# Chunk attention: outputs two tiles behind the weighing, and the last output behind the local projection

### What is the reference?

```python
xn = _layernorm(x)
s = chunk_attention(xn)             # 16 heads of 8, chunks of 64
g = _silu(experts(xn))
x = x + s * g
xn = _layernorm(x)
s = causal_attention(xn)            # 16 heads of 64
g = _silu(local_transformer(xn))    # shift_token, qkv, l2norm, rotary, window 64, two layers
x = x + s * g

# chunk_step, per chunk of 64 tokens, with the memory M that the chunks before left
scores = jnp.where(mask, -jnp.inf, jnp.einsum('bhid,bhjd->bhij', qi, ki) * scale)
attn_out = jnp.einsum('bhij,bhjd->bhid', jax.nn.softmax(scores), vi)
chunk_out = attn_out + 0.1 * jnp.einsum('bhid,bhde->bhie', qi, M)
```

### What was edited?

Tile t is now followed by the output rows and the projection of tile t - 2 instead of t - 1, with the copies and the adds in step. The first keys of the second sequence are spread before GpSimd waits for the memory, the output of tile 0 goes into the middle of the memory's chain, the weights of tile 3 are softened after the output of tile 1, and 24 matmuls that keep the clock are left out. Behind the last tile the local projection of queries and keys waits for the first low part alone and comes ahead of the output rows of tile 7; the cosines come ahead of the last add and of the second sequence's variances.

```diff
--- before.py
+++ after.py
@@ -63,7 +63,7 @@
 W1V = DH2 + 1
 RING = 4
 
-WARM_UPS = (46, 8, 24, 24)
+WARM_UPS = (46, 8, 24)
 
 PAIR_STEPS = (0, 1, 2, 3, 4, 5, 6, 7)
 QK_SCALE = 8.0
@@ -871,11 +871,12 @@
             e.wait_ge(m["c_scores_done"], t - 1)
             spread_keys(e, m, t).then_inc(z["chunk_kbd_ready"], 1)
 
+        keys(NT)
         e.wait_ge(z["chunk_mem0_ready"], 1)
-        keys(NT)
+        keys(NT + 1)
         spread_memory(e, m, 1).then_inc(z["chunk_mem1_ready"], 1)
         spread_values(e, m, 1).then_inc(z["chunk_spread1_ready"], 1)
-        for t in range(NT + 1, TT):
+        for t in range(NT + 2, TT):
             keys(t)
         for i, (name, raw) in enumerate(z2):
             e.wait_ge(z["chunk_z2_high"], i + 1)
@@ -930,7 +931,7 @@
             if t and t + 2 < TT:
                 scores(t + 2)
             if t >= 2:
-                output_rows(t - 1)
+                output_rows(t - 2)
             e.wait_ge(z["chunk_pT_ready"], 2 * (t + 1))
             if t >= 1:
                 e.wait_ge(z["chunk_o_ready"], t)
@@ -943,23 +944,21 @@
                                    m["pT0"][:, hp, rows], m["vbd"][:, s, 2 * n + c, 2 * hp:2 * hp + 2, :].rearrange("p h d -> p (h d)"),
                                    start=True, stop=True)
             ins.then_inc(z["chunk_o_done"], 1)
-            if t == 1:
-                keep_clock(e, m, 5, WARM_UPS[3])
-                output_rows(0)
-            if t >= 1:
-                project(t - 1)
-
+            if t >= 2:
+                project(t - 2)
 
         e.wait_ge(z["chunk_n_ready"], 1)
         turned_shifted(e, m, z, 0, 7)
         turned_normed(e, m, z, 0, 6)
-        output_rows(TT - 1)
-        project(TT - 1)
-
-        e.wait_ge(z["chunk_nT_low"], 2)
+        output_rows(TT - 2)
+        project(TT - 2)
+        e.wait_ge(z["chunk_nT_low"], 1)
         for x in range(2):
             project_local(e, m, z, 0, x, LOCAL_BANK + x)
+        output_rows(TT - 1)
+        e.wait_ge(z["chunk_nT_low"], 2)
         project_pair(e, m, f, 0)
+        project(TT - 1)
         e.wait_ge(z["raw_ready"], 1)
         e.wait_ge(z["square_ready"], 1)
         project_local(e, m, z, 0, 2, LOCAL_BANK)
@@ -984,9 +983,11 @@
                     e.wait_ge(z["chunk_o_done"], t)
                 e.activation(m["pT0"][:, 4 * b:4 * b + 4, :].rearrange("p h i -> p (h i)"), m["bank"][:, 2 + b, :], ACT.Copy
                              ).then_inc(z["chunk_pT_ready"], 1)
-            if t >= 1:
-                copy_out(t - 1)
-            if t + 2 < TT:
+            if t >= 2:
+                copy_out(t - 2)
+            if t == 2:
+                exps(3)
+            if t != 1 and t + 2 < TT:
                 exps(t + 2)
             if t in (4, 5):
 
@@ -995,8 +996,9 @@
                 e.activation(m[name + "H"][:], raw, ACT.Copy).then_inc(z["chunk_z2_high"], 1)
         shifted_rows_high(e, m, z, 0, 7)
         normed_high(e, m, z, 0, 6)
+        copy_out(TT - 2)
+        take_qk(e, m, z, 0)
         copy_out(TT - 1)
-        take_qk(e, m, z, 0)
         e.wait_ge(z["proj_done"], 3)
         take_values(e, m, z, 0)
 
@@ -1042,22 +1044,26 @@
             link(e.tensor_tensor(prod, m["starts"][:, :, c, :].unsqueeze(2).broadcast_to((P, NB, DH0, R0)),
                                  steps[:, c % 2, :, c // 2], ALU.mult))
             link(e.tensor_reduce(m["starts"][:, :, c + 1, DH0:R0], prod, AX.X, ALU.add))
-        output(0)
+            if c == NT:
+                output(0)
         spread_memory(e, m, 0).then_inc(z["chunk_mem0_ready"], 1)
-        for t in range(1, TT):
+        output(1)
+        soften(3)
+        for t in range(2, TT):
             if t + 2 < TT:
                 soften(t + 2)
             output(t)
-            add(t - 1)
+            add(t - 2)
             if t == NT + 1:
                 twice_variances(e, m, z, link, 0)
             if t == NT + 2:
                 twice_normed(e, m, z, link, 0)
         shifted_rows_low(e, m, z, 0, 7)
         normed_low(e, m, z, 0, 6)
+        add(TT - 2)
+        cosines(e, m, z, link, 0, 0)
         add(TT - 1)
         twice_variances(e, m, z, link, 1)
-        cosines(e, m, z, link, 0, 0)
 
 FIRST_KEYS, LAST_KEYS = (0, 1), (2, 3)
 PAIRS = NB * NHP
```

### What does the profiler show before the change?

How to read it: one execution, slowest core, us unless ns; L and a number is a source line. 1 busy time by engine, 2 the same in 40 slices (tenths; PEclk the granted TensorE clock), 3 DMA queues, 4 the chain that set the end, 5 groups by cost and what they waited for, 6 DMA issues and landing times.

```text
span 572.9 us, 12552 instructions; the slowest of 8 cores (566.9 to 572.9 us)
## 1 busy us (share of the span) xinstructions
PE 519.5 (91%) x4856; PEld 419.0 (73%) x4880; DVE 466.0 (81%) x866; ACT 353.1 (62%) x838; POOL 230.6 (40%) x159
## 2 busy tenths in 40 slices
PE   7979799999968987699999989889899999989796
PEld 7869799999956675366776656668766767666686
DVE  5999999999999787988888966568888888866353
ACT  3837676767542555577777666657387678746342
POOL 1015376342252645546554420426554455501111
PEclk8979899999997998899999999999999999989899
DMA  6992100000002000000000002000100000000001
GB/s 193 211 304 96 46 21 1 2 1 2 2 1 84 12 1 9 20 20 20 20 20 20 2 20 84 2 0 12 28 10 20 20 21 20 20 2 1 1 1 37
DMA packets 13404, 20.18 MB, mean 35 GB/s; under 512 B 3097, under 2 KB 8610, under 8 KB 13346
## 3 DMA queue, kind: packets, MB, share of 16 engines
q1 hardware_dynamic: 13346, 19.38, 12.3%
HBM read 13.81 MB, written 0.52 MB: 25 GB/s over the span
## 4 chain that ended last, share of the span: by engine, by line
PE 41%; DVE 13%; ACT 8%; issue 6%; POOL 1%; ACTq 0%; DVEq 0%; POOLq 0%
PE bank L1345 6%; PE bank L1076 6%; PE bank L740 4%; ACT early L1508 4%; PE bank L1774 3%; PE bank L1375 2%; PE bank L1348 2%; PE bank L732 2%; PE bank L1417 2%; PE bank L1331 2%; DVE nmax L1652 2%; PE bank L1394 2%; PE bank L1362 1%; PE bank L1782 1%; PE bank L1094 1%
## 5 line engine op out<-in xcount | busy, mean ns | idle before, releaser
L1508 ACT ACTIVATE early<-bank,nmax 128x512 f32<-128x512 f32 (+3 forms) x128 | 66.2, 525 | 79.6 <-PE bank L1076 40.0
L624 PE MATMUL bank<-w,turned 128*128 128x128 f32 x576 | 73.6, 283 | 3.1 <-issue 3.1
L624 PEld LDWEIGHTS bank<-w,turned 128*128 128x128 f32 x576 | 70.6, 199 | 4.2 <-issue 3.2
L1652 DVE TENSOR_REDUCE nmax<-bank 128x2 f32<-128x1024 f32 (+1 forms) x64 | 51.2, 821 | 26.4 <-PE bank L1348 26.2
L472 ACT ACTIVATE turned<-bank,b 128x256 f32<-128x256 f32 x144 | 56.6, 480 | 22.0 <-PE bank L611 22.0
L765 POOL TENSOR_TENSOR work<-work,sint 128x512 f32<-128x512 f32 x28 | 37.2, 1344 | 74.6 <-ACT work L750 74.6
L113 POOL TENSOR_TENSOR nrm<-nrm,minus_half 128x16 f32<-128x16 f32 x16 | 58.9, 3684 | 4.5 <-DVE nrm L774 3.2
L565 POOL TENSOR_TENSOR acc<-acc,ys 128x256 f32<-128x256 f32 x32 | 26.9, 841 | 59.8 <-ACT ys L482 59.6
L1605 POOL TENSOR_TENSOR early<-v,rsum 128x512 f32<-128x512 f32 x16 | 27.2, 1701 | 54.5 <-DVE rsum L1659 54.5
L611 PE MATMUL bank<-xH,w1H 128*128 128x256 f32 x144 | 43.7, 304 | 0.0
L1076 PE MATMUL bank<-early 128*64 128x512 f32 (+3 forms) x256 | 41.5, 445 | 0.4 <-DVE kL L106 0.4
(11 more groups left out here) (290 smaller groups left out, 1470.0 us busy)
## 6 DMA issues: line engine op xcount, KB each, us to landing
v2s<-v SPq DMA_DIRECT2D x30, 130.0 KB, 2.3
w_raw<-in_w SPq DMA_DIRECT2D x3, 768.0 KB, 10.2
w<-in_w SPq DMA_DIRECT2D x3, 768.0 KB, 7.9
early<-early SPq DMA_DIRECT2D x8, 128.0 KB, 3.1
wqkv_raw<-in_wqkv SPq DMA_DIRECT2D x1, 768.0 KB, 5.5
turned<-in_wqkv SPq DMA_DIRECT2D x1, 768.0 KB, 4.8
x<-in_x SPq DMA_DIRECT2D x2, 256.0 KB, 4.0
woT<-in_woT SPq DMA_DIRECT2D x1, 512.0 KB, 9.4
```

Of the source, the lines that this page charges most:

```text
L624: ins = e.matmul(m["bank"][:, 4 + i % 2, n * P:(n + 1) * P], m["hact"][:, i % 2, f, n * P:(n + 1) * P], m["w2"][:, x, f, :], start=(f == 0 ...
L1508: ins = e.activation(m["p1"][:, h, KOFF[k]:KOFF[k] + KLEN[k]], m["bank"][:, FS + h, AT[k]:AT[k] + KLEN[k]], ACT.Exp, bias=m["nmax"][:, p % ...
L1652: ins = e.tensor_reduce(m["nmax"][:, p % 2, k, :], m["bank"][:, FS:FS + 2, AT[k]:AT[k] + KLEN[k]], AX.X, ALU.max, negate=True)
```

### How long did it take before?

| what | us |
|---|---|
| time, median of 3 (lowest to highest) | 575.43 (573.46 to 575.92) |
| the profiled execution: its time | 574.72 |
| its span on the slowest core | 572.9 |
| TensorE matmul busy | 519.5 (91%) |
| VectorE busy | 466.0 (81%) |
| ScalarE busy | 353.1 (62%) |
| GpSimd busy | 230.6 (40%) |
| chunk stage, first turning of weights to the local projection | 172.3 to 218.6 |
| granted TensorE clock, as a share of full speed: 178 to 187 us, 187 to 213, 218 to 222 | 0.81, 1.00, 0.61 |

### What did the forecast say?

TensorE was taken to set a tile's pace, with GpSimd's in-order work delaying the stage's end. From 575.4 us, less 4.3 at the start, plus 6.7 at the end and 1.0 for the clock: 578.8 us, range 573.8 to 582.0.

### What happened to the run time?

About level: a run takes 0.24% more time than it did.

The changed kernel takes 576.85 us in the median of 22 runs, the kernel before 575.11 us: a ratio of 1.0024, 95% interval 1.0015 to 1.0033. It is slower by 1.4 us (0.0024 of 575.1), a little, but beyond the interval.

The account below looks back on a forecast made before the run.

Parts of the forecast that it names:

- GpSimd's list: End of the chunk stage: variance power ahead of rotation and norms' power makes unit queries and keys 6.7 us later.
- The main mechanism: Chunk stage: tiles start earlier, gaining 4.3 us, but late second-sequence variances hold up GpSimd at the end, losing 6.7 us.
- the clock's 1.0 us: TensorE, idle while unit queries and keys are late: idle stretches end at the lower clock, adding 1 us.
- the step from the rows of one core to the time of the slowest of eight: Whole kernel: shifts read from timeline rows were added directly to the kernel's time, 575.4 us, giving 578.8.
- The start: First chunk tiles: tile 3 turned 4.7 us earlier, at an estimated 187.3, about 4.3 us lasting to the normed rows.
- The projection: End of the chunk stage: local projection starts 0.7 us earlier, no longer waiting for the second low part.

### Why was the prediction right in its direction and wrong in its size?

The prediction was 578.8 us, 3.4 us above the kernel before; measured were 1.4 us. It was the sum of three terms: 4.3 us gained at the start of the chunk tiles, 6.7 us lost at the end of the stage because the power of the second sequence's variances comes late and heads GpSimd's list, and 1.0 us lost to TensorE's clock. The main mechanism and the direction were right. Two steps failed: the clock's 1.0 us, which did not come on top, and the step from the rows of one core to the time of the slowest of eight.

The main cause of the outcome is GpSimd's order, and it was shown. The changed kernel computes the cosines, then the last add, then the second sequence's variances; GpSimd waits for these variances before it rotates and takes the norms' power. With the changed kernel's GpSimd order put right (rotation and norms first) the time was 570.7 and 571.2 us against 574.4 to 576.0 us of the kernel before, and the first unit queries and keys came 5.5 us earlier than in the changed kernel. With the new order of the end alone, and the tiles as before, the kernel was 0.92% slower. So, if the two parts add up, the start of the tiles is worth about 0.7%, and the end of the stage takes that and 0.24% more.

Point by point:

- The start: tile 3 was to be turned 4.7 us earlier and 4.3 us was to last to the normed rows. Counted from the first turning of weights, as are the marks below, it was turned 5.0 us earlier; 3.9 us lasted to tile 4 and to the turning of the normed rows (38.2 us behind the first turning, 42.1 before). What was missed is TensorE's wait of 1.06 us for the sum of tile 0, which took 1.20 us on VectorE instead of 0.29 beside GpSimd's spreading of keys. Leaving out the 24 clock-keeping matmuls alone brought the projection 1.1 us earlier and the time 1.8 us down.
- The projection was to start another 0.7 us earlier, and did. But its matmuls also ran at the full clock (0.40 instead of 0.63 us each), so the norms' sums came 5.4 us earlier, not 5.0.
- GpSimd's list: the order of its steps came as forecast, and its lengths nearly. From the norms' sums to the unit queries and keys the way became 6.8 us longer, where the prediction's numbers make 7.4 (5.0 gained and then 2.4 behind). The norms' power took 2.89 us in the trace instead of the 3.3 taken, and the cosines 3.3 instead of 3.65. With the new order of the end alone the unit queries and keys came 5.75 us later, not 6.7. The kernel before pays for this list too, though less: there the variance power began at 220.46 us, and memsets, rotation and norms' power followed without a gap up to the unit operation (trace time of its core 2). With GpSimd's order put right, 4.1 of the 5.4 us that the sums come earlier reach the unit queries and keys.
- One cost was not seen at all: the unit operation itself took 2.20 us instead of 1.23, because it now starts 0.13 us behind GpSimd's next rotation. That is why a delay of 1.4 us at the unit queries and keys is one of 2.4 at their turning. With GpSimd's order put right it takes 1.23 us again. The forecast had 2.4 us (6.7 less 4.3) at both marks; that the turning came just so late is luck: the way up to the unit operation was forecast 1.0 us too long, and the unit operation itself 1.0 us too short.
- The clock is the first step that failed. The prediction added 1.0 us for the lower clock behind TensorE's idle stretch. The clock did fall, to 0.50 from 225 to 237 us of the trace, the turning took 1.97 instead of 1.09 us, and the way from the turning to the first exponential of the pair attention grew from 8.2 to 9.1 us. But the kernel before falls to 0.50 as well, a little later (within 238 to 246 us), and from that exponential to the first values it took 7.3 us against 6.6 in the changed kernel. In sum both take 15.6 us, and from the turning to the last instruction 343.5 and 343.4. So the size of the term was near, but it was charged on top of a kernel that pays nearly the same a little later. The Trainium skill, TensorE: Matmul & The Clock Gate, Part 1, says that the throttled state is the default and that activity releases it; by that rule the turning behind the idle stretch runs at 1.2 GHz, and this trace agrees with its 1.97 us at a granted 0.50.
- From the stage to the time, the second step that failed: in the profiles the median core ends 2.2 us later, counted from the first turning, but the slowest core only 1.2 (402.2 to 403.4 us). In the kernel before the cores lie further apart (397.9 to 402.2 us; 401.3 to 403.4 after), and core 5, the last by this count, had reached the projection 1.5 us behind the others, with a granted clock of 0.57 from 181 to 185 us of the trace; after, all eight reach it together. The time is the slowest core's. Over the executions compared (12 of the kernel before, taken beside the experiments, and 18 of the changed kernel) the mean of the eight cores rose by 1.6 us (571.4 to 572.9) and the slowest by 1.0 (573.9 to 574.9). The prediction moved one core's rows and took all cores to be that one.

In sum, 1.0 of the 2.0 us between forecast and measurement is the clock term, and the rest the step from one core to the slowest of eight, which makes 1.0 us in the profiles and 0.6 in the means of the executions. Why the cores lie closer together after the change no run here settles.

### What carries over to other kernels?

When work is moved behind other work on one engine, look at who else waits for it: an operation of 1.6 us that another engine's list has at its head holds up all that stands behind it there, however ready that is. Reorder the waiting engine's list in the same edit. And do not charge a lower clock for a new idle stretch before you have looked whether the kernel already pays for one close behind it: here 0.9 us were lost ahead of the first exponential and 0.7 won back behind it.

### What did the runs show of the hardware?

A small VectorE operation can last as long as the GpSimd operation beside it: the maximum of 128x16 numbers with a constant (L774) took 0.17 us with GpSimd idle and 1.24 us where GpSimd's rotation (1.28 us) had begun 0.07 us earlier, both ending at 223.8 us, in the kernel with the 24 matmuls left out. The unit operation, with two inputs in SBUF, took 2.20 us beside a rotation and 1.23 without. It goes the other way too: a variance power of 1.64 us took 2.55 where VectorE's rotated sum had begun 0.17 us earlier. The Trainium skill, SBUF — State Buffer, Who interferes with whom, says that VectorE and GpSimd share a port pair under an exclusive lock, that a VectorE instruction with two inputs in SBUF contends with a GpSimd instruction that reads SBUF, and that issue order decides who is blocked. These three pairs agree: in each the later starter was the longer. Another does not: the rotated sum, also with two inputs in SBUF, began 0.07 us behind the norms' power of the changed kernel (224.44 and 224.37 us) and took its usual 1.23 us, so not every later starter is held.

A stretch of matmuls put in to hold TensorE's clock (46 instead of 8 in the changed kernel) held it while it lasted (0.40 us a matmul up to 228.4 us on core 6), but a wait of 3 us behind it was followed by a turning at the lower level there (1.97 us). On four other cores the first exponential behind the same wait came 8.3 to 8.5 us after the turning instead of 9.1.
